# Four graph layers on one core: loops written out, buffer slots modulo three, quotient rows loaded one group earlier

## What was changed

All engines' group loops are written out in plain instructions with constant waits (the initial increments of semaphores that stood for "the iteration before the first" go). Row slots, one-hot and quotient buffers go by the group number modulo 3 (modulo 5 for row slots of the last two layers). SyncE loads the quotients of group g+6 where it loaded those of g+5, and a one-hot tile waits for the fetch of three groups earlier. In the first layer the five columns of a one-hot tile lie 130 elements apart instead of 128. A `nop` ahead of each group's gathers goes.

```diff
+        def hot_shape(l):
+            return (C[l], P + 2) if l == 0 else (1, C[l] * P)
+        def hot_column(l, g, a, c):
+            return hot(l, g)[:, a, c, 0:P] if l == 0 else hot(l, g)[:, a, 0, c * P:(c + 1) * P]
...
-            i = s % U % HR
+            i = g % HR
...
-            w, i = ROWW[l], ROW_SLOT[l][s]
+            w, i = ROWW[l], g % RS[l]          # RS = [3, 3, 5, 5]
...
-                if not isinstance(g, int) or g >= 2:
-                    sp.wait_ge(hot_ready[l], g - 1)
+                if g >= HR:
+                    sp.wait_ge(hot_ready[l], g - HR + 1)
...
-                with nc.sync.Fori(1, IT) as it:
-                    for s in range(U):
-                        load_indices(l, it * U + s, s)
-                        load_srow(l, it * U + s, s)
-                        store_rows(l, it * U + (s - U), s)
-                for s in range(U):
-                    store_rows(l, NG - U + s, s)
+                load_srow(l, U)
+                for g in range(NG):
+                    if g + U < NG:
+                        load_indices(l, g + U)
+                    load_srow(l, g + U + 1)
+                    store_rows(l, g)
...
-            def gather_group(l, loads, s):
-                pool.wait_ge(idx_loaded[s], loads + 16 * IT * l)
-                nc.gpsimd.nop(nofuse=True)
+            def gather_group(l, g):
+                s = g % U
+                pool.wait_ge(idx_loaded[s], loads(l, g))
...
-                before, of = SLOT_BEFORE[l][s]
-                act.wait_ge(row_stored[l][of], it * 16 + 16 * (before + 2))
-                act.wait_ge(row_read[l], it * U + (s + READ0 + 2 + U * before + of - s))
+                if g >= RS[l]:
+                    act.wait_ge(row_stored[l][(g - RS[l]) % U], stores(g - RS[l]))
+                if g >= RS[l] - 1:
+                    act.wait_ge(row_read[l], g - RS[l] + 2)
...
-                with nc.scalar.Fori(0, IT - 1) as it:
-                    for s in range(U):
-                        act_group(it, s)
-                for s in range(U):
-                    act_group(IT - 1, s)
+                for g in range(NG):
+                    if g + 3 < NG:
+                        put_mask(l, g + 3)
...
-                    with nc.tensor.Fori(0, IT) as it:
-                        for s in range(U):
-                            fetch(it, s, 0)
-                            fetch(it, s, 1)
+                    for g in range(NG):
+                        fetch(g, 0)
+                        fetch(g, 1)
...
-            def hot_tile(l, s, a):
-                return v.tensor_scalar(hot(l, s)[:, a, :], srow16(l, s), nid5[:, a:a + 1], None, ALU.is_equal)
-            def wait_hot(l, it, s):
-                dve.wait_ge(srow_loaded[s], it * 16 + 16 * (IT * l + 1))
-                dve.wait_ge(fetched[l][1], it * U + s + 1)
+            def hot_tile(l, g, a):
+                rows = hot_shape(l)[0]
+                return v.tensor_scalar(hot(l, g)[:, a, :, 0:C[l] * P // rows],
+                                       srow16(l, g).rearrange("n (c e) -> n c e", c=rows),
+                                       nid5[:, a:a + 1], None, ALU.is_equal)
+            def wait_hot(l, g):
+                dve.wait_ge(srow_loaded[g % U], loads(l, g))
+                if g >= HR:
+                    dve.wait_ge(fetched[l][1], g - HR + 1)
...
-            def run_groups(group, marks):
-                with nc.vector.Fori(0, IT - 1) as it:
-                    step.enter(it, U * marks)
-                    for s in range(U):
-                        group(it, s)
-                step.leave(IT - 1)
-                for s in range(U):
-                    group(IT - 1, s)
```

More of the change, by code:

```diff
@@ L55 @@
 HR = 3
-FILL0 = 8
 SOFT = (0, 3)
@@ L59 @@
 LATE = [{}, {40: None, 41: 43, 42: 44}, {40: None, 41: 43, 42: None, 43: 44}, {40: None, 41: 43, 42: 44}]
[L60 to L63, removed]
+RS = [3, 3, 5, 5]
 JB = 9
@@ L139, in gnn, with hot @@
         drows = rows_big[0:NP, 0:DRING * J].rearrange("p (s c) -> p s c", s=DRING)
-        def hot(l, s):
-            n = NT * C[l] * P // 2
-            i = s % U % HR
+        def hot_shape(l):
+            return (C[l], P + 2) if l == 0 else (1, C[l] * P)
+        def hot_column(l, g, a, c):
+            return hot(l, g)[:, a, c, 0:P] if l == 0 else hot(l, g)[:, a, 0, c * P:(c + 1) * P]
+        def hot(l, g):
+            rows, pitch = hot_shape(l)
+            n = NT * rows * pitch // 2
+            i = g % HR
             space, o = wz[:, :, :].rearrange("p a c -> p (a c)"), i * n
@@ L147, in hot @@
                 space, o = before_loops if l == 1 else spare_big[:, :, :].rearrange("p a c -> p (a c)"), 0
[L148 removed]
+            return space[0:NP, o:o + n].bitcast(BF16).rearrange("p (a c e) -> p a c e", a=NT, c=rows)
         ends = rows_big[0:NP, 0:NK * 256]
@@ L321, in row_slot, with stores @@
             return space[:, o:o + G * w].rearrange("p (j c) -> p j c", c=w)
-        def later(it, s, n):
-            return it + (s + n) // U, (s + n) % U
+        def stores(g):
+            return 16 * (g // U + 1)
         def run_store(l, g):
-            return run_tab[l][0:EP, :].rearrange("(p j) c -> p j c", j=J)[:, bass.ds(g * G, G), :]
+            return run_tab[l][0:EP, :].rearrange("(p j) c -> p j c", j=J)[:, g * G:(g + 1) * G, :]
         def bank_blocks(l):
@@ L435, in load_er @@
                 sp.dma_start(er_raw, er_edges[0:EP, :].rearrange("(p j) h -> p j h", j=J)).then_inc(er_loaded, 16)
-            for s in range(2, U):
-                load_indices(0, s, s)
+            for g in range(2, U):
+                load_indices(0, g)
             sp.wait_ge(quot_ready, 1)
@@ L450, in _ @@
                 if l > 0:
-                    for s in range(U):
-                        load_indices(l, s, s)
+                    for g in range(U):
+                        load_indices(l, g)
                     if l == 3:
@@ L542, in _ @@
                 if l == 0:
-                    gather_group(0, 16, 0)
+                    gather_group(0, 0)
                     fetch_dst_rows()
-                    gather_group(0, 16, 1)
+                    gather_group(0, 1)
                     scatter_er(1)
-                    for s in range(2, U):
-                        gather_group(0, 16, s)
                 elif l == 3:
                     scatter_er(2)
-                with nc.gpsimd.Fori(0 if l else 1, IT) as it:
-                    for s in range(U):
-                        gather_group(l, it * 16 + 16, s)
+                for g in range(0 if l else 2, NG):
+                    gather_group(l, g)
                 for s in range(U):
-                    pool.wait_ge(row_stored[l][s], 16 * (IT + 1))
+                    pool.wait_ge(row_stored[l][s], 16 * IT)
                 for k in range(NK):
@@ L626, in weigh_rows @@
                                                    scale=wexp[:, s, 0, h, j:j + 1])
-                    if l == 0 and h == 0 and (not isinstance(g, int) or g + 1 < NG):
+                    if l == 0 and h == 0 and g + 1 < NG:
                         copy_turned(g + 1)
@@ L772, in _, with fetch @@
                 pe.wait_ge(split_ready[l], 1)
-                def fetch(it, s, q):
-                    g = it * U + s
-                    if isinstance(g, int) and g >= NG:
+                def fetch(g, q):
+                    if g >= NG:
                         return
@@ L817, in _ @@
                 if l == 0:
-                    def round_of(it, s):
-                        fetch(*later(it, s, 2), 0)
-                        turn(*later(it, s, 1))
-                        fetch(*later(it, s, 2), 1)
-                        dots(*later(it, s, 1))
-                    for n in range(2):
-                        fetch(0, n, 0)
-                        fetch(0, n, 1)
-                    turn(0, 0)
-                    dots(0, 0)
-                    with nc.tensor.Fori(0, IT - 1) as it:
-                        for s in range(U):
-                            round_of(it, s)
-                    for s in range(U):
-                        round_of(IT - 1, s)
-                else:
-                    with nc.tensor.Fori(0, IT) as it:
-                        for s in range(U):
-                            fetch(it, s, 0)
-                            fetch(it, s, 1)
+                    for g in range(2):
+                        fetch(g, 0)
+                        fetch(g, 1)
+                    turn(0)
+                    dots(0)
+                    for g in range(NG):
+                        fetch(g + 2, 0)
+                        turn(g + 1)
+                        fetch(g + 2, 1)
+                        dots(g + 1)
+                else:
+                    for g in range(NG):
+                        fetch(g, 0)
+                        fetch(g, 1)
                 pe.wait_ge(tail_ready, l + 1)
@@ L1198, in fetch_steps, with sum_weighed @@
                 return at
```

(89 more changed lines are left out.)

228 lines of the change are left out of this document (96 added, 132 removed).

## What the kernel has to compute

```python
# layer 0: attention of two heads over x[src] + edge features, batch norm
h_edge = ((atom[src] + bond) @ W).reshape(-1, H, D)
s = leaky_relu(einsum('ehd,hd->eh', h_edge, attn_l) + er[dst])
ex = exp(s - segment_max(s, dst)[dst]);  alpha = ex / segment_sum(ex, dst)[dst]
ft = segment_sum(h_edge * alpha[..., None], dst)
# layer 1: four Gaussian kernels of the edge's 3 attributes
for k in range(4): rst += segment_sum(h[:, k, :][src] * g[:, k:k+1], dst)
# layer 2: maximum over the edges
s = segment_max(f[src] * norm[src] * norm[dst], dst)
# layer 3: attention with one head
out = segment_sum(alpha[:, None] * h[src], dst)
```

## The kernel as it stood

| | |
|---|---|
| time, median of 3 | 3576.71 us |
| profiled execution | 3572.6 us, span 3570.8 us |
| mean granted TensorE clock | 0.894 |
| instructions | 71127 |
| TensorE busy | 2837.4 us (79%) |
| VectorE busy | 2461.2 us (69%) |
| GpSimd busy | 2297.8 us (64%) |
| ScalarE busy | 1369.3 us (38%) |
| chain that ended last, by engine | PE 31%, DVE 21%, POOL 18%, issue 17%, DMA 8% |
| loop of the first layer | lies in 240 to 880 us |
| of the second | about 1000 to 1810 us |
| of the third | about 1950 to 2640 us |
| of the last | about 2730 to 3460 us |

### Profiler output for the unedited kernel

One profiled execution on the slowest core, in us unless ns is written; L12 is line 12 of the kernel. 1 busy time (PEld: TensorE's weight loads), 2 busy tenths in 40 slices (PEclk: granted clock), 3 DMA queues, 4 the chain that ended last, 5 costly groups with the idle time before them and its releaser, 6 DMA issues.

```text
span 3570.8 us, 71127 instructions
## 1 busy us (share of the span) xinstructions
PE 2837.4 (79%) x19376; PEld 2041.1 (57%) x19376; DVE 2461.2 (69%) x8030; ACT 1369.3 (38%) x5560; POOL 2297.8 (64%) x2256
## 2 busy tenths in 40 slices
PE   1499888887458888888846899999982799999993
PEld 1377666665436555555535666666651566666663
DVE  6489787777647777777783455555564588887886
ACT  1267666556316776777771000000000133333332
POOL 6777777777356665666615666666646766666653
PEclk9899998998579999999975999999985899999995
DMA  7145444444114444444443133322321232222221
GB/s 211 32 138 158 138 141 136 136 137 130 62 41 140 167 166 166 164 161 153 156 178 79 43 80 79 77 73 79 79 77 24 55 81 79 80 74 78 80 69 39
DMA packets 169186, 377.94 MB, mean 106 GB/s; under 512 B 77699, under 2 KB 102515, under 8 KB 157238
## 3 DMA queue, kind: packets, MB, share of 16 engines
q1 hardware_dynamic: 87782, 290.46, 22.0%
q0 software_dynamic: 81104, 84.82, 13.0%
HBM read 155.32 MB, written 219.59 MB: 105 GB/s over the span
## 4 chain that ended last, share of the span: by engine, by line
PE 31%; DVE 21%; POOL 18%; issue 17%; DMA 8%; DVEq 3%; ACT 1%; SPq 1%; POOLq 0%; ACTq 0%
PE ps L785 30%; POOL ring_big L521 14%; DMA xw<-quot_tab 5%; DVE rows_big L1240 4%; DVE rows_big L1330 3%; POOL rows_big L558 3%; DVE ring_big L1097 3%; DVE rows_big L1216 2%; DVE wz L1075 2%; DVEq L83 1%; DMA rows_big<-dst_rows,bound_i 1%; POOL er_edges L532 1%; DVE ring_big L1096 1%; DMA run_tab<-rows_big 1%; DVE spare_big L1330 1%
## 5 line engine op out<-in xcount | busy, mean ns | idle before, releaser
L521 POOL DMA_INDIRECT ring_big<-x_tab,idx x1485 | 1456.4, 981 | 801.6 <-issue 427.7
L785 PE MATMUL ps<-gauss,wz 125*128 125x320 bf16 x7560 | 1071.7, 305 | 182.9 <-DVE wz L1075 143.0
L785 PEld LDWEIGHTS ps<-gauss,wz 125*128 125x128 bf16 x7560 | 748.7, 100 | 504.3 <-DVE ring_big L1097 106.8
L521 POOL DMA_INDIRECT ring_big<-in_x,idx x585 | 610.6, 1044 | 180.6 <-issue 177.7
L785 PE MATMUL ps<-er_mx,wz 125*128 125x320 bf16 x3780 | 563.8, 315 | 146.2 <-DVE wz L1075 126.1
L785 PE MATMUL ps<-spare_big,wz 125*128 125x320 bf16 x3375 | 519.6, 317 | 86.0 <-DVE wz L1075 81.4
L1216 DVE SCALAR_TENSOR_TENSOR rows_big<-rows_big,wexp 128x65 f32<-128x65 f32 x2088 | 523.0, 279 | 78.8 <-DVEq L1207 67.7
L785 PEld LDWEIGHTS ps<-er_mx,wz 125*128 125x128 bf16 x3780 | 384.9, 103 | 324.8 <-DVE ring_big L1097 103.9
L645 ACT ACTIVATE rows_big<-ring_big,gauss 128x64 f32<-128x64 f32 x1944 | 467.8, 333 | 248.4 <-DMA run_tab<-rows_big 150.2
L1097 DVE COPY_PREDICATED ring_big<-mask,ps 128x192 f32<-128x192 uint8 (+2 forms) x1440 | 551.0, 383 | 11.5
L625 ACT ACTIVATE rows_big<-ring_big,wexp 128x64 f32<-128x64 f32 x2106 | 515.1, 336 | 0.0
(11 more groups left out here) (258 smaller groups left out, 2012.0 us busy)
## 6 DMA issues: line engine op xcount, KB each, us to landing
run_tab<-rows_big SPq DMA_DIRECT2D x36, 2304.0 KB, 7.9
run_tab<-rows_big SPq DMA_DIRECT2D x36, 1188.0 KB, 4.6
xw<-quot_tab SPq DMA_DIRECT2D x135, 218.8 KB
run_tab<-rows_big SPq DMA_DIRECT2D x45, 594.0 KB, 3.0
rows_big<-in_edge_attr SPq DMA_DIRECT2D x45, 576.0 KB, 4.0
run_tab<-rows_big SPq DMA_DIRECT2D x45, 576.0 KB, 5.7
ring_big<-x_tab,idx POOLq DMA_INDIRECT x1485
run_tab<-spare_big SPq DMA_DIRECT2D x9, 2304.0 KB, 8.0
```

Source lines behind the costliest of these rows:

```text
L521: nc.gpsimd.indirect_dma_start(ring[:, s, j, 0:D], None, x_tab[l], bass.IndirectOffsetOnAxis(ap=idx[:, s, j:j + 1], axis=0)).then_inc(gath ...
L785: last = nc.tensor.matmul(ps[:, BANK0[l][q] + c - c0, 0:NB * D], hot(l, s)[:, a, c * P:(c + 1) * P], split(l)[:, t, a * NB:(a + 1) * NB, : ...
```

## A guess before measuring

The bound differed by layer: GpSimd in the first, row-slot reuse in the second, TensorE mostly busy in the third and last. Savings 10 + 92 + 27 + 45 = 174 us from 3577 gave 3403, rounded to 3400 us (3325 to 3475).

## Timing with the edit

New time over old: 0.9478, so faster.

The changed kernel takes 3392.52 us (median of 4 runs, 3383.89 to 3393.39) against 3577.9 us for the kernel before on the same chip. The ratio is 0.9478, 95% interval 0.9459 to 0.9498: 185.4 us, or 5.2%, less. The profiled execution spans 3391.6 us.

A forecast was written before the change was run, and what follows sets the result against it.

The forecast's parts named there:

- The term for the jumps: Last layer: writing out VectorE's loop removes 8 jumps of 5.3 us plus some register waits, 45 us.
- The term for the row slots: Second layer: reusing row slots after two groups holds groups at 18.05 us; modulo three saves 92 us.
- The next bound: Second layer, after the slots: TensorE plus VectorE's time to the fifth one-hot tile, about 16.0 us a group.
- The term for the quotients: Third layer: loading quotients one group earlier ends VectorE's wait for them, 0.6 x 45 = 27 us.
- The term for the first layer: First layer: GpSimd's gathers bound it and stay; wider columns touch no bounding term; 10 us for contention.
- The rival: All layers: fetching written-out code stalls TensorE 1.5 us in each of 180 groups, about 3670 us; chance of slower 0.04.

## Afterwards

### Why the prediction was right in its time and wrong in its parts

The forecast was 3400 us (3325 to 3475) and the kernel took 3392.52 us. That the total came out is luck. Of its four terms two were far off in size, one too small and one too large, and their errors met; the other two had about the right size, but for the most part not from what the prediction gave as the reason.

**The main cause of the gain is that VectorE no longer jumps back in its group loops.** With VectorE's loops alone written out, the old kernel went from 3577.55 to 3465.35 us, 112 of the 185 us. With all five engines' loops written out it was 3467.82 us, the same. With VectorE's loop kept but 15 groups long, so that a layer jumps back once and not seven times while 30 of 45 groups (40 before) still do their waits by register arithmetic, it was 3474.31 us against 3574.41 us beside it: 100 of the 112 us. So it is in the main the jump, not the loop's arithmetic.

**The term for the jumps (45 us, last layer only) was too small by more than half.** The prediction read 5.3 us of "issue" on VectorE ahead of each iteration in the last layer's chain of waits, took it eight times (a layer jumps back seven times), and counted it there alone. But every layer's loop jumps back. The second layer's chain of waits shows it too, with 7.49 us of "issue" right behind the branch. In the third layer the sums of idle time hide it: they give 10 us to "issue" and 171 us to the quotients' DMA, since a jump in front of a wait that is still open is counted with the wait. With the loops written out, the second layer's loop went from 790 to 749 us, the third's from 652 to 618 or 621, the last's from 682 to between 638 and 649; the first layer's, where GpSimd sets the pace, gained nothing. The price of a jump is also more than VectorE's idle time: behind one TensorE had stood idle 6.3 us, its granted clock was 0.85 of the full 2.4 GHz in that group, and 105 matmuls kept it busy 17.0 us in place of 14.4.

**The term for the row slots (92 us) was about five times too large.** It took the second layer's 18 us a group, saw ScalarE wait 150 us for row stores, and concluded that slots used again after two groups set the pace. But the stores had room: after the change ScalarE still waited 149 us for them, while the groups had shrunk from 92 us in five to mostly 16.3 us each. With the old slots put back in the changed kernel it took 3410.35 us, 17.8 us more. The wrong step was to take an engine's idle time for a cost without following the group's own clock: the lengths 21.8, 19.4, 17.8, 16.3, 16.8 us come back every five groups in step with the loop, and the longest lies at the jump. The next bound, forecast at 16.0 us a group (TensorE's matmuls plus the time VectorE takes to the fifth one-hot tile), came out near: a group of the changed kernel has 14.44 us of matmuls and a wait of 1.90 us for a one-hot tile, 16.3 us. But the kernel before already had one group in five at 16.3 us, with its old slots.

**The term for the quotients (27 us, third layer) had the right size, and mostly not from its reason.** The prediction said that VectorE's wait for the quotients' DMA goes when they are loaded one group earlier, and that 0.6 us in each of 45 groups of the loop comes of it. With quotients and one-hot buffers as before the kernel took 3422.28 us, 29.8 us more. By the traces 12 us of that lie in the third layer's start, which the sum did not count, and 9 in its loop. Even these 9 are not firm: with nothing but the loops written out, and every quotient load as it was, the third layer's loop already took 618 us, against 619 in the changed kernel, and VectorE's wait for the quotients' DMA had fallen from 171 to 33 us. So the reason is worth 0 to 9 us, not 27. Nor does that wait measure a cost: it was 33, 84 and 156 us with all loops written out, with VectorE's alone, and with VectorE's loop 15 groups long, and the third layer's loop was 618, 621 and 634 us, 18 to 34 us under the 652 of before.

**The term for the first layer (10 us) had the right size, and a cause that the prediction did not name.** It said that the two elements more between columns touch nothing that bounds, and gave 10 us for contention without saying between what. The columns are what eases it: with them 128 elements apart again, the compare that makes a one-hot tile fell from 537 to 375 ns, the gathers rose from 1010 to 1034 ns, and the kernel took 3404.73 us, 12.2 us more. The Trainium skill, VectorE: DVE Perf Modes, section "What auto-detection actually checks", says that a one-source 16-bit operation from SBUF to SBUF runs in the four-element mode, with both ports, only if the outermost dimensions of source and destination are both even, or equal. Here the source is one run of 640 and the padded destination 5 rows, and by its figures (an estimate: 640 elements at 0.96 GHz, by four and by two) the mode below costs 167 ns more. The trace agrees, with 162 ns, and its records have the source as one run of 640 and the padded destination as 5 rows of 128. The Trainium skill, SBUF — State Buffer, section "Who interferes with whom", says that such two-port operations and GpSimd block each other; the trace agrees in direction, with 24 ns a gather; no run looked at the ports.

**The starts of the layers were not in the sum**, and gave 52 us by the traces: 8.5, 12, 11.6 and 19.9. In the first two layers the loops gave that back (with the quotient and one-hot buffers as before in the changed kernel the starts were 7 and 12 us longer and the loops 10 and 9 us shorter). In the last layer the third load of quotients had stood on SyncE behind a load that waits 33 us for a scatter, and VectorE idled 30.8 us for it. The changed kernel loads three first, and this start was 17 us shorter even with the old quotient buffers; the order of these loads had no run of its own. The sum came out because the jumps were short by 65 us and the last layer's start (about 17 us) left out, while the slots were long by 74 us.

The rival, that written-out code stalls the engines because all of it has to be fetched (3670 us), did not show: written-out loops were never slower in layers two to four. In the first layer the loop took 5 and 7 us more with all loops and with VectorE's alone written out, and no run says why.

### What to carry to other kernels

A wait that a profile names says what came last. It does not say what the wait costs: here 171 us of waiting for a DMA became 33, 84 or 156 us in three kernels that left every load as it was and only took jumps away, and the loop around it got 18 to 34 us shorter. Before pricing a wait, list the starts of one operation per group and look for the period of the loop in them. If the longest group returns once an iteration, write the loop of the engine that paces it longer first; here 15 groups in place of 5 in one engine gave 100 of the 185 us, and the others' loops cost nothing measurable. Order the issues in a queue so that a cheap load does not stand behind one that waits for another engine, and where GpSimd's gathers set the pace, try making VectorE's two-port operations slower (12 us here).

### What was not expected of the hardware

- A jump back on VectorE cost 5.1 to 5.5 us ahead of the last layer's first operation (seven times, 37 us). In the records of that trace the branch itself lasts 63 ns; the next instruction of VectorE then comes 2.8 to 3.2 us later in the first, third and last layers and 6.6 to 7.5 us later in the second, where a part of it can be a wait. Where the loop ends and does not jump, it comes after 0.14 and 0.05 us in the first and last layers. The Trainium skill, Advanced Engine Details and Errata, section "Control Flow Timing", gives about 51 ns for a branch and 108 ns for compare and branch; the measurement decides, and the jump as a whole is fifty to a hundred times that.
- Whether the time goes into fetching code again stays open. One instruction queue brought 3 packets in the 7 us around one jump, and 275 in the whole kernel before, against 154 with VectorE's loops alone written out and 205 with its loop 15 groups long. That fits, but no run told it apart from other causes.
- The same jump on the four other engines cost nothing measurable: 3465.35 us with them, 3467.82 us without. In the trace of before, where they jump back, their next instruction follows the branch within 0.3 us.
- With the loops of all engines written out, VectorE's one-hot compare of 896 elements in the last layer (2880 to 3300 us) took 541 ns on the mean, and 528 in the changed kernel, against 457 before. It is not VectorE's own jumps: with its loops alone written out it took 462 ns, and the last layer's loop was 11 us shorter (638 against 649 us). Writing out the other engines' loops may so have cost something here; no run shows which of them, or why.
